# Causal attention inside a one-layer kernel: values one step later, the last two diagonal tiles in one step, evictions moved between the masks, two output products ahead of the last spreads

## The diff under test

- The values of a step are multiplied one step later: TensorE issues the scores of step n+2 before the values of step n-1. There are four `ap` buffers instead of three.
- The last two diagonal tiles of a pair (256 and 128 query columns) form one step: one exponential of 2 x 384 columns and one mask over both. A pair has 3, 7, 11 or 15 steps instead of 4, 8, 12 or 16.
- VectorE copies the output of pair p-1 between the first and the second mask of pair p, instead of at the end of its own pair, where an inversion could stand ahead of it.
- The first two output products stand between the spreads of pairs 24 to 27 and those of pairs 28 to 31, instead of behind all of them.
- For the room of the fourth buffer, `turn` shares its place with `g2b`, whose load moves from the first stage to the end of `att_sync`; VectorE waits for it at the start of `o_vector`.

```diff
-    head = [j for both in itertools.zip_longest(off[:4], diag) for j in both if j is not None]
-    return head + off[4:]
+    off, diag = [(j,) for j in range(4 * blk)], [(4 * blk,), (4 * blk + 1,), (4 * blk + 2, 4 * blk + 3)]
+    head = [j for both in itertools.zip_longest(off[:3], diag) for j in both if j is not None]
+    return head + off[3:]
...
     scores(0)
     scores(1)
-    for n, (p, j) in enumerate(STEPS):
-        blk, m, skip = p // 8, p % 8, skipped(p, j)
-        first, last = n == FIRST[p], n + 1 == FIRST[p + 1]
+    for n in range(len(STEPS) + 1):
         if n + 2 < len(STEPS):
             scores(n + 2)
-        if blk and n == FIRST[p] + 3:
-            spread(p - 8)
-        if j >= 4 * blk:
-            t.wait_ge(c.a_msk, 4 * p + j - 4 * blk + 1)
-        else:
-            t.wait_ge(c.a_exp, n + 1)
...
-    for p in range(NPAIR - 8, NPAIR):
+        if n:
+            p = STEPS[n - 1][0]
+            if p >= 8 and n - 1 == FIRST[p] + 3:
+                spread(p - 8)
+            values(n - 1)
+    for p in range(NPAIR - 8, NPAIR - 4):
         spread(p)
+    t.wait_ge(c.a_exp, len(STEPS))
+    t.wait_ge(c.p2_wld, 16)
+    for i in range(2):
+        out_product(t, c, i)
+    for p in range(NPAIR - 4, NPAIR):
+        spread(p)
...
-        if n >= 3:
-            a.wait_ge(c.a_pv, n - 2)
+        if n >= APN:
+            a.wait_ge(c.a_pv, n - APN + 1)
...
+    def leave(p):
+
+        v.wait_ge(c.a_pv, FIRST[p + 1])
+        if p >= 8:
+            v.wait_ge(c.a_ladd, 2 * (p - 7))
+        for o, bank in zip((c.aoa, c.aob), o_banks(c, p)):
+            v.tensor_copy(o[0:68, 512 * (p % 8):512 * (p % 8 + 1)],
+                          bank[0:68, 0:512]).then_inc(c.a_ev, 1)
+
     for p in range(NPAIR):
-        blk, m = p // 8, p % 8
         mask(p, 0)
+        if p:
+            leave(p - 1)
         mask(p, 1)
-        if blk:
+        if p >= 8:
             scale(p - 8)
         mask(p, 2)
-        mask(p, 3)
         if p >= 4 and p % 4 == 0:
             invert(p // 4 - 1)
-        v.wait_ge(c.a_pv, FIRST[p + 1])
-        if blk:
-            v.wait_ge(c.a_ladd, 2 * (p - 7))
-        for o, bank in zip((c.aoa, c.aob), o_banks(c, p)):
-            v.tensor_copy(o[0:68, 512 * m:512 * (m + 1)],
-                          bank[0:68, 0:512]).then_inc(c.a_ev, 1)
+    leave(NPAIR - 1)
```

More of the change, by code:

```diff
@@ L64, in late_sync @@
 def late_sync(s, c):
-    s.dma_start(c.g2b[:, :], c.D["g2b"].ap()).then_inc(c.s_gains, 16)
     s.dma_start(c.rcon[:, :], c.D["c_route"].ap()).then_inc(c.s_gains, 16)
@@ L659, in front_vector @@
     v.tensor_scalar_mul(c.p2nmub[:, :], c.fmu[:, :], -1.0).then_inc(c.f_mu, 1)
-    v.wait_ge(c.s_gains, 32)
 def front_scalar(a, c):
@@ L739, with key_steps, spans, width @@
 NPAIR = 32
-def key_tiles(p):
+APN = 4
+def key_steps(p):
     blk = p // 8
-    off, diag = list(range(4 * blk)), list(range(4 * blk, 4 * blk + 4))
-    head = [j for both in itertools.zip_longest(off[:4], diag) for j in both if j is not None]
-    return head + off[4:]
-STEPS = [(p, j) for p in range(NPAIR) for j in key_tiles(p)]
-FIRST = [STEPS.index((p, key_tiles(p)[0])) for p in range(NPAIR)] + [len(STEPS)]
+    off, diag = [(j,) for j in range(4 * blk)], [(4 * blk,), (4 * blk + 1,), (4 * blk + 2, 4 * blk + 3)]
+    head = [j for both in itertools.zip_longest(off[:3], diag) for j in both if j is not None]
+    return head + off[3:]
+STEPS = [(p, js) for p in range(NPAIR) for js in key_steps(p)]
+FIRST = [STEPS.index((p, key_steps(p)[0])) for p in range(NPAIR)] + [len(STEPS)]
 def skipped(p, j):
     return 128 * max(0, j - 4 * (p // 8))
+def spans(p, js):
+    place = 0
+    for j in js:
+        yield j, skipped(p, j), place
+        place += 512 - skipped(p, j)
+def width(p, js):
+    return sum(512 - skipped(p, j) for j in js)
 def o_banks(c, s):
@@ L769, in scores @@
     def scores(n):
-        p, j = STEPS[n]
-        blk, m, skip = p // 8, p % 8, skipped(p, j)
+        p, js = STEPS[n]
+        blk, m = p // 8, p % 8
         if n >= 2:
@@ L774, in scores, with values @@
         for r in range(2):
[L775 to L778, removed]
-        mm.then_inc(c.a_sc, 1)
+            for j, skip, o in spans(p, js):
+                mm = t.matmul((c.pA, c.pB)[n % 2][:, 512 * r + o:512 * (r + 1) + o - skip],
+                              kv[64 * r:64 * r + 64, m, j * 128:(j + 1) * 128],
+                              qv[64 * r:64 * r + 64, m, blk * 512 + skip:(blk + 1) * 512],
+                              start=True, stop=True)
+        mm.then_inc(c.a_sc, 1)
+    def values(n):
+        p, js = STEPS[n]
+        blk, m = p // 8, p % 8
+        first, last = n == FIRST[p], n + 1 == FIRST[p + 1]
+        if js[0] >= 4 * blk:
+            t.wait_ge(c.a_msk, 3 * p + js[0] - 4 * blk + 1)
+        else:
+            t.wait_ge(c.a_exp, n + 1)
+        if first and p >= 2:
+            t.wait_ge(c.a_ev, 2 * (p - 1))
+        if first and p >= 9:
+            t.wait_ge(c.a_mul, 2 * (p - 8))
+        for r, bank in enumerate(o_banks(c, p)):
+            for j, skip, o in spans(p, js):
+                mm = t.matmul(bank[0:68, skip:512], vv[:, j, 2 * m + r, 0:68],
+                              c.ap[n % APN][:, 512 * r + o:512 * (r + 1) + o - skip],
+                              start=first and j == js[0], stop=last and j == js[-1])
+        mm.then_inc(c.a_pv, 1)
     def spread(p):
@@ L794, in att_tensor @@
     scores(1)
-    for n, (p, j) in enumerate(STEPS):
-        blk, m, skip = p // 8, p % 8, skipped(p, j)
-        first, last = n == FIRST[p], n + 1 == FIRST[p + 1]
+    for n in range(len(STEPS) + 1):
         if n + 2 < len(STEPS):
             scores(n + 2)
-        if blk and n == FIRST[p] + 3:
-            spread(p - 8)
-        if j >= 4 * blk:
-            t.wait_ge(c.a_msk, 4 * p + j - 4 * blk + 1)
-        else:
-            t.wait_ge(c.a_exp, n + 1)
[L806 to L813, removed]
-    for p in range(NPAIR - 8, NPAIR):
+        if n:
[10 more added lines that the diff above has]
+    for p in range(NPAIR - 4, NPAIR):
         spread(p)
 def att_scalar(a, c):
-    for n, (p, j) in enumerate(STEPS):
-        w = 512 - skipped(p, j)
+    for n, (p, js) in enumerate(STEPS):
+        w = width(p, js)
         src = (c.pA, c.pB)[n % 2][:, :].rearrange("p (r t) -> p r t", t=512)
-        dst = c.ap[n % 3][:, :].rearrange("p (r t) -> p r t", t=512)
-        if n >= 3:
-            a.wait_ge(c.a_pv, n - 2)
+        dst = c.ap[n % APN][:, :].rearrange("p (r t) -> p r t", t=512)
+        if n >= APN:
+            a.wait_ge(c.a_pv, n - APN + 1)
         a.wait_ge(c.a_sc, n + 1)
@@ L831, in att_vector @@
     omv = c.p2omla[:, :].rearrange("p (m t) -> p m t", t=S)
-    tri = c.triu[:, :].unsqueeze(1).broadcast_to([128, 2, 128])
+    tri = c.triu[:, :].unsqueeze(1).unsqueeze(1)
     def scale(p):
@@ L842, in mask @@
     def mask(p, q):
-        n = STEPS.index((p, 4 * (p // 8) + q))
-        pv = c.ap[n % 3][:, :].rearrange("p (r t) -> p r t", t=512)[:, :, 0:128]
+        js = ((4 * (p // 8),), (4 * (p // 8) + 1,), (4 * (p // 8) + 2, 4 * (p // 8) + 3))[q]
+        n = STEPS.index((p, js))
+        pv = c.ap[n % APN][:, :].rearrange("p (r q t) -> p r q t", r=2, q=2)[:, :, 0:len(js), 0:128]
         v.wait_ge(c.a_exp, n + 1)
-        v.tensor_tensor(pv, pv, tri, OP.mult).then_inc(c.a_msk, 1)
+        v.tensor_tensor(pv, pv, tri.broadcast_to([128, 2, len(js), 128]),
+                        OP.mult).then_inc(c.a_msk, 1)
     def invert(g):
+        v.wait_ge(c.a_ladd, 8 * (g + 1))
+        if g >= 2:
+            v.wait_ge(c.a_bc, 8 * (g - 1))
         l, rl = c.al[g % 2], c.arl[g % 2]
-        v.wait_ge(c.a_ladd, 8 * (g + 1))
         v.reciprocal(l[64:68, :], l[64:68, :]).then_inc(c.a_rl, 1)
         v.wait_ge(c.a_rl, 2 * g + 1)
-        if g >= 2:
-            v.wait_ge(c.a_bc, 8 * (g - 1))
         v.tensor_copy(rl[64:68, :], l[64:68, :]).then_inc(c.a_rl, 1)
+    def leave(p):
[5 more added lines that the diff above has]
+                          bank[0:68, 0:512]).then_inc(c.a_ev, 1)
     for p in range(NPAIR):
-        blk, m = p // 8, p % 8
         mask(p, 0)
+        if p:
+            leave(p - 1)
         mask(p, 1)
-        if blk:
+        if p >= 8:
             scale(p - 8)
         mask(p, 2)
-        mask(p, 3)
         if p >= 4 and p % 4 == 0:
             invert(p // 4 - 1)
-        v.wait_ge(c.a_pv, FIRST[p + 1])
-        if blk:
-            v.wait_ge(c.a_ladd, 2 * (p - 7))
-        for o, bank in zip((c.aoa, c.aob), o_banks(c, p)):
-            v.tensor_copy(o[0:68, 512 * m:512 * (m + 1)],
-                          bank[0:68, 0:512]).then_inc(c.a_ev, 1)
+    leave(NPAIR - 1)
     for p in range(NPAIR - 8, NPAIR - 4):
@@ L899, in att_sync @@
             s.wait_ge(c.t_out, 16 * i)
-        s.dma_start_transpose(c.turn[:, :].rearrange("p (k t) -> p k t", t=128),
+        s.dma_start_transpose(c.turn.rearrange("p (k t) -> p k t", t=128),
```

(23 more changed lines are left out.)

## The computation

```python
def _mla(h, Wq, Wdkv, Wuk, Wuv, Wo):
    q = (h @ Wq).reshape(B, S, HEADS, hd)
    c = h @ Wdkv
    k = (c @ Wuk).reshape(B, S, HEADS, hd)
    v = (c @ Wuv).reshape(B, S, HEADS, hd)
    scores = jnp.einsum('bqhd,bkhd->bhqk', q, k) / jnp.sqrt(hd)
    causal = jnp.tril(jnp.ones((S, S), bool))
    a = jax.nn.softmax(jnp.where(causal, scores, -1e9), axis=-1)
    out = jnp.einsum('bhqk,bkhd->bqhd', a, v).reshape(B, S, D)
    return out @ Wo
...
x = x + _mla(_rmsnorm(x, g1), Wq, Wdkv, Wuk, Wuv, Wo)
x = x + _moe(_rmsnorm(x, g2), gate_w, w1, w2)
```

## Baseline

| what | value |
|---|---|
| time, median of 3 | 1668.22 us |
| profiled execution | 1669.44 us, span of the slowest core 1667.9 us |
| spans of the cores | 1642.2 to 1667.9 us |
| PE busy | 1395.7 us (84%) |
| DVE busy | 733.3 us (44%) |
| ACT busy | 587.3 us (35%) |
| POOL busy | 370.9 us (22%) |
| attention, first exponential to last values | about 458 to 831 us |
| last values to first output product | 831 to 853.6 us |

### One profiled run, no edit

One profiled execution on the slowest core, in us unless ns is written; L12 is line 12 of the kernel. 1 busy time (PEld: TensorE's weight loads), 2 busy tenths in 40 slices (PEclk: granted clock), 3 DMA queues, 4 the chain that ended last, 5 costly groups with the idle time before them and its releaser, 6 DMA issues.

```text
span 1667.9 us, 24618 instructions; the slowest of 8 cores (1642.2 to 1667.9 us)
## 1 busy us (share of the span) xinstructions
PE 1395.7 (84%) x7697; PEld 617.6 (37%) x7697; DVE 733.3 (44%) x1210; ACT 587.3 (35%) x740; POOL 370.9 (22%) x450
## 2 busy tenths in 40 slices
PE   3778899999967788888868429999999999999476
PEld 1234445544312222222224215445544554454122
DVE  3356766647655655334277511212221222123556
ACT  2122222212245678899814212122212221222211
POOL 5113322248542212201114420000000000006320
PEclk9789899999957889999979759999999999999788
DMA  9845326389999999890059979997999998928796
GB/s 205 148 99 116 74 51 97 75 124 133 139 134 229 224 149 132 135 138 6 2 147 257 210 154 180 185 195 150 185 190 181 196 192 155 206 93 297 247 313 249
DMA packets 160245, 266.42 MB, mean 160 GB/s; under 512 B 70496, under 2 KB 78048, under 8 KB 160096
## 3 DMA queue, kind: packets, MB, share of 16 engines
q0 software_dynamic: 49504, 124.53, 41.5%
q1 hardware_dynamic: 110592, 139.91, 37.8%
HBM read 231.33 MB, written 100.40 MB: 199 GB/s over the span
## 4 chain that ended last, share of the span: by engine, by line
PE 66%; DVE 10%; DMA 10%; issue 7%; ACT 4%; POOL 1%; SPq 1%; DVEq 0%; ACTq 0%; POOLq 0%; PEldq 0%
PE ps L1461 15%; PE pA L1429 8%; PE pB L1429 7%; PE pA L235 5%; PE pA L285 4%; PE ps L811 4%; ACT ap L826 3%; DMA p4x<-x 3%; PE pA L775 3%; PE pA L239 3%; DMA h_sp<-oh 2%; PE pB L775 2%; PE pw L811 2%; DVE ap L846 2%; PE pA L300 2%
## 5 line engine op out<-in xcount | busy, mean ns | idle before, releaser
L1461 PE MATMUL ps<-p3w,mhT 128*128 128x512 bf16 x1152 | 254.5, 379 | 1.9 <-issue 1.9
L826 ACT ACTIVATE ap<-pA,p2nmub 128x1024 bf16<-128x1024 f32 (+1 forms) x160 | 176.3, 1102 | 62.4 <-PE pA L775 57.4
L1587 DVE TENSOR_SCALAR my<-ps,mgate 128x512 f32<-128x512 f32 x78 | 58.3, 750 | 309.8 <-PE ps L1461 308.0
L235 PE MATMUL pA<-fxT,fw 128*128 128x512 bf16 x512 | 134.3, 421 | 33.5 <-ACT flq L256 14.6
L1461 PEld LDWEIGHTS ps<-p3w,mhT 128*128 128x128 bf16 x1152 | 111.0, 98 | 129.6 <-issue 2.0
L811 PE MATMUL ps<-ap,p2vaug 128*68 128x512 bf16 (+1 forms) x320 | 123.7, 387 | 38.9 <-DVE ap L846 37.8
L1548 ACT ACTIVATE mh<-pA 128x512 bf16<-128x512 f32 x78 | 46.2, 597 | 305.2 <-PE pA L1429 296.2
L826 ACT ACTIVATE ap<-pB,p2nmub 128x1024 bf16<-128x1024 f32 (+3 forms) x160 | 142.2, 889 | 22.3 <-PE pB L775 21.9
L1429 PE MATMUL pA<-p3w,mxT 128*128 128x512 bf16 x576 | 132.0, 383 | 3.9 <-PEq L1484 3.9
L1429 PE MATMUL pB<-p3w,mxT 128*128 128x512 bf16 x576 | 130.2, 379 | 0.5 <-issue 0.5
L1573 DVE COPY mhT<-pt 128x1024 bf16<-128x1024 bf16 x39 | 26.9, 690 | 151.1 <-PE pt L1441 143.7
(11 more groups left out here) (240 smaller groups left out, 2211.5 us busy)
## 6 DMA issues: line engine op xcount, KB each, us to landing
p3w<-w POOLq DMA_DIRECT2D x15, 4096.0 KB, 44.2
hbuf<-zero SPq DMA_DIRECT2D x8, 4377.5 KB, 34.9
ybuf<-my SPq DMA_DIRECT2D x36, 512.0 KB, 8.7
ybuf<-zero POOLq DMA_DIRECT2D x1, 11776.0 KB, 131.5
mx<-hbuf SPq DMA_DIRECT2D x36, 257.5 KB, 7.8
fx<-x SPq DMA_DIRECT2D x16, 512.0 KB, 7.8
oxn<-x SPq DMA_DIRECT2D x16, 512.0 KB, 10.5
h_sp<-oh SPq DMA_DIRECT2D x16, 512.0 KB, 15.1
```

The lines of the kernel that those rows point to most:

```text
L235: m = t.matmul(bank, wv[:, n // 8, k, 128 * m0:128 * (m0 + 1)], xv[:, k, :], start=(k == 0), stop=(k == DK - 1))
L826: a.activation(dst[:, :, 0:w], src[:, :, 0:w], AF.Exp, bias=c.p2nmub[:, p % 8:p % 8 + 1]).then_inc(c.a_exp, 1)
L1461: m = t.matmul(c.ps(4 + sl), c.mhT[:, 128 * k:128 * (k + 1)], c.p3w2[:, o:o + 512], start=(k == 0), stop=(k == 15))
L1587: v.tensor_scalar_mul(c.my[n % 2][:, sl * 512:(sl + 1) * 512], c.ps(4 + sl), c.mgate[n % 2][:, :]).then_inc(c.m_yev, 1)
```

## A guess before measuring

Attention lies whole on the path, with ACT busy 291.5 of about 373 us and idle 82; gains 24 + 22 + 12 + 4 = 62 us take 1668 to 1606 us, range 1584 to 1638.

## On the chip

Run time went down by 3.5%.

The changed kernel took 1611.88 us and the kernel before 1669.76 us, each the median of 4 runs. One run of each was in the chip's slower state (1731.23 and 1781.78 us); without these two the medians are 1608.96 and 1668.22 us, and their ratio is 0.9645 with a 95% interval of 0.9599 to 0.9691, faster by 3.1 to 4.0%. The profiled execution took 1606.09 us, the fastest of the four, with a span of 1604.5 us on its slowest core, 63.4 us under the span before.

What follows compares the result with a forecast made beforehand.

Steps and rivals of the forecast that it cites:

- the pairs of the last two blocks: Attention, last two blocks: diagonal head no longer stops ACT, 1.5 us x 16 pairs, 24 us, merged step included.
- the stops at five inversions: Attention: mask directly follows VectorE's inversion, ACT runs two steps further; 4 us at each of five, some low clock, together 22 us.
- the short pairs of the first two blocks: Attention, first two blocks: about 1.5 us x 16 lost, 12 counted because copies, masks and GpSimd's sums still share them.
- behind the last values: Tail after attention: the 22.5 us stay, but VectorE no longer waits 4.9 us for the first output product: 4 us.
- the main mechanism: Attention: ACT idles 82 us for scores standing in TensorE's fixed order behind values awaiting a mask; the change cuts these waits.
- most of the 0.47 us of a 256-column exponential stays: Merged diagonal step: a 256-column exponential cost 0.47 us, most stays as columns; counted within the 24 us.
- The forecast's rival: Masks stretch beside GpSimd, inversions wait for sums; only last block and tail gain, some 20 us: 1648 us; within 2% 0.13.
- Its stretched masks: Rival's part in attention: copies between masks run while GpSimd adds, so the second mask stretches and delays the values.
- the next stage's loads: Stage behind attention: its loads are triggered by its own events and shift with it; no size given.

## Looking back

### Why the prediction was right, and which terms were not

The forecast was 1606 us, faster, by four gains that sum to 62 us: 24 us from the pairs of the last two blocks, 22 from the stops at five inversions, 12 from the short pairs of the first two blocks, and 4 behind the last values. The median was 1611.88 us, and the profiled spans differ by 63.4 us. The direction and the main mechanism held, ACT waiting less for scores behind masked values. Inside the sum two terms were far off, one too small by about 17 us and one too large by about 15. That the total came within 2 us of the profiled difference is luck.

**The main cause, as far as the traces show it: ACT waited less for scores.** Attention went from 373.0 to 316.8 us, and 46.1 of these 56.1 us are idle time of ACT, which fell from 81.5 to 35.3 us. Before, every pair stopped at its diagonal. These are TensorE's and then ACT's rows of the kernel before at the diagonal of the last pair; the brackets are idle time before the instruction and what ended it.

```profile
817.41 0.38 PE L811 MATMUL ps<-ap,p2vaug 128*68 128x512 bf16 x1 [0.40 <-DVE ap L846]
...
819.90 0.32 PE L811 MATMUL ps<-ap,p2vaug 128*68 128x384 bf16 x1 [0.27 <-DVE ap L846]
820.06 0.32 PE L811 MATMUL pt<-ap,p2vaug 128*68 128x384 bf16 x1
820.32 0.39 PE L775 MATMUL pA<-p2qT,p2kT 64*128 64x512 bf16 x2
```
```profile
819.44 0.68 ACT L826 ACTIVATE ap<-pB,p2nmub 128x512 bf16<-128x512 f32 x1
820.81 1.11 ACT L826 ACTIVATE ap<-pA,p2nmub 128x1024 bf16<-128x1024 f32 x1 [0.69 <-PE pA L775]
```

The second diagonal tile's values wait for their mask until 819.90, the next scores stand behind them in TensorE's order until 820.32, and ACT, done at 820.12, waits until 820.81. That mask was late for a reason of its own. VectorE's rows of the same moment, kernel before:

```profile
815.78 0.69 DVE L872 COPY aoa<-pw 68x512 f32<-68x512 f32 x1 [9.28 <-PE ps L811]
816.39 0.68 DVE L872 COPY aob<-ps 68x512 f32<-68x512 f32 x1
816.98 0.28 DVE L846 TENSOR_TENSOR ap<-ap,triu 128x256 bf16<-128x256 bf16 x1
818.42 1.33 DVE L846 TENSOR_TENSOR ap<-ap,triu 128x256 bf16<-128x256 bf16 x1 [1.16 <-ACT ap L826]
```

The first mask stands directly behind the copies. The second took 1.33 us where the first took 0.28; GpSimd was adding the sums from 818.35 to 819.61 us. The page "SBUF — State Buffer" of the Trainium skill, section "SBUF: two separate sides", says that a VectorE operation with two SBUF inputs and a GpSimd operation that reads SBUF exclude each other for a whole instruction; the trace agrees, since the mask has two SBUF inputs and ended 0.14 us after GpSimd's addition. The other way round it was GpSimd that took longer: the first mask fell into the addition before (816.67 to 818.38), kept its 0.28 us, and that addition took 1.71 us instead of 1.26. By the records that addition had begun 0.31 us ahead of the mask, so which of the two holds the other up is not read from the order of their starts. In the changed kernel the same diagonal reads so, VectorE first and then TensorE:

```profile
761.34 0.29 DVE L876 TENSOR_TENSOR ap<-ap,triu 128x256 bf16<-128x256 bf16 x1 [9.38 <-ACT ap L854]
761.55 0.68 DVE L895 COPY aoa<-pw 68x512 f32<-68x512 f32 x1
762.15 0.68 DVE L895 COPY aob<-ps 68x512 f32<-68x512 f32 x1
763.14 0.71 DVE L876 TENSOR_TENSOR ap<-ap,triu 128x256 bf16<-128x256 bf16 x1 [0.31 <-ACT ap L854]
```
```profile
762.71 0.41 PE L809 MATMUL ps<-ap,p2vaug 128*68 128x512 bf16 x1
...
765.05 0.35 PE L809 MATMUL ps<-ap,p2vaug 128*68 128x384 bf16 x1
...
767.01 0.33 PE L809 MATMUL ps<-ap,p2vaug 128*68 128x256 bf16 x2 [0.25 <-DVE ap L876]
```

The first mask is done at 761.63 and its values start at 762.71; the second is done at 763.85, after 0.71 us beside GpSimd's addition, and its values start at 765.05. So these masks are 1.1 and 1.2 us ahead of TensorE, about one step of 1.0 us, where before TensorE stood waiting for both. Only the merged mask, which stands behind the two scalings, is still waited for (0.25 us). ACT's one stop at this diagonal is 0.15 us, at 765.99, for scores that stand behind two spreads.

**What the traces do not separate.** Three things came together: the slack of the later values, the earlier place of the first mask on VectorE, and the merged step. How much of the 46.1 us each of them gave was argued and not tested, since no kernel with one part undone was run. Four readings narrow it.

- In the last block the pair in which an inversion stood took 16.2 us before, like the others, and still 9.7 us were gained in that block. So the copies behind an inversion are not what cost time there.
- In the two pairs behind these inversions GpSimd copied sums instead of adding them, and the second mask took 0.29 us instead of 1.33. Those pairs took 16.0 us. So the long mask cost a pair of the last block about 0.2 us.
- In the first block the order on VectorE did hold up the first mask. In its second pair the exponential was done at 463.79, VectorE then made the two copies (464.03 to 465.32), the mask started at 465.24, and TensorE stood still for 1.33 us until 465.66. More slack or another order could each have shortened that.
- The merged step took away a stop that no mask explains. Before, in every pair of the last three blocks, ACT waited at least 0.27 us behind the short exponential of the last tile, for scores that TensorE could only start when the exponential two steps earlier was done. TensorE's row and then ACT's, kernel before:

```profile
822.07 0.39 PE L775 MATMUL pA<-p2qT,p2kT 64*128 64x512 bf16 x2 [0.16 <-ACT ap L826]
```
```profile
821.83 0.47 ACT L826 ACTIVATE ap<-pB,p2nmub 128x256 bf16<-128x256 f32 x1
822.56 1.11 ACT L826 ACTIVATE ap<-pA,p2nmub 128x1024 bf16<-128x1024 f32 x1 [0.27 <-PE pA L775]
```

In the last block ACT's busy time fell by 0.37 us a pair. With the 0.27 us this makes 0.64 us of the 1.2 us that a pair gained. By this reading about half of the gain there goes with the merged step, and the slack and the order of VectorE share the rest.

**The last two blocks' pairs: forecast 24 us, measured about 20.** The forecast took 1.5 us a pair, from 16.2 us down to the 14.7 that ACT's steps fill. Pairs of the last block went from 16.2 to 15.0 us in the mean (the block's length over eight), by 1.2, and those of the third block without an inversion from 12.2 to 10.9, by 1.3. The forecast also said that most of the 0.47 us of a 256-column exponential stays when it is merged. More than half of it went: exponentials of 0.69 and 0.47 us became one of 0.90, and ACT's busy time fell by 10.0 us over all 32 pairs, 0.3 us each.

**The short pairs of the first two blocks: forecast 12 us, measured about 29.** In the first block a pair without an inversion went from 5.4 to 3.1 us, 2.3 each, and in the second from 8.65 to 7.33, 1.3 each (times 8 pairs: 18.3 and 10.5). The forecast put 1.5 us on each and counted half, because copies, masks and GpSimd's sums share those pairs. They do, but before, ACT also waited 1.4 to 2.1 us for the scores of the last diagonal tile in six of the eight pairs of the first block, and 0.3 to 0.9 us more at the start of the next pair; in an ordinary pair of the second block its waits add up to 1.4 to 2.2 us. Part of it is the clock: before, TensorE stood 1.3 to 1.5 us at a mask in most pairs of the first block and its 512-column matmuls behind such a stop mostly took 0.61 us instead of 0.38, and the block's granted clock rose with the change from 0.57 to 0.71. This is the term that was too small.

**The inversions: forecast 22 us, measured about 7.** This is the step that failed: how far an inversion's stop shrinks. The reasoning was that a mask now follows an inversion directly and that ACT may run two steps further, so that each of five would give back 4 us and some of the low clock. Over the ordinary pairs of its block, a pair with an inversion cost an extra 6.5 us in the first block, 8.3 in each of two in the second and 4.8 in each of two in the third before; it costs 9.9, 6.8 and 0.9 now. That is 3.4 us lost once, 1.5 us gained twice and 3.9 us gained twice. The ordinary pairs include those right behind a stop, which are slower (8.6 and 7.7 us in the second block of the changed kernel, the rest 6.9), so a few us lie between this term and the one above by the way of counting. Only in the third block, with more steps behind each inversion, did it nearly vanish; in the last it had cost nothing before either. VectorE and then ACT in the first and second block of the changed kernel:

```profile
477.61 6.54 DVE L885 RECIPROCAL al<-al 4x1024 f32<-4x1024 f32 x1 [2.45 <-POOL al L961]
484.25 0.68 DVE L887 CAST arl<-al 4x1024 bf16<-4x1024 f32 x1
484.97 0.29 DVE L876 TENSOR_TENSOR ap<-ap,triu 128x256 bf16<-128x256 bf16 x1
```
```profile
487.18 0.90 ACT L854 ACTIVATE ap<-pB,p2nmub 128x768 bf16<-128x768 f32 x1 [9.43 <-PE pB L789]
...
510.36 0.90 ACT L854 ACTIVATE ap<-pA,p2nmub 128x768 bf16<-128x768 f32 x1 [5.36 <-PE pA L789]
```

The reciprocal itself is as long as before (6.54 us). In the second block ACT's stop went from 7.06 us to 5.36, by 1.7 us and not 4; the extra step and the copies that no longer stand between inversion and mask are in it together. In the first block it grew, from 8.09 to 9.43 us, because the copies of pair p-1 now stand inside pair p, so the fourth pair's sums are not ready when the inversion comes and VectorE first waits 2.45 us for GpSimd. The forecast's rival, in which masks stretch beside GpSimd and inversions wait for sums so that only some 20 us are gained, had named that wait; it came true in the first block alone. Its stretched masks came true too, but in the last block TensorE reached them late enough. After each stop the clock was still low, as the 0.53 to 0.63 us matmuls behind the stops show, and the second block's granted clock did not move (0.83 and 0.83).

**The tail: forecast 4 us, measured 5.2.** The two early products ran from 780.98 to 790.23 us, under the last inversion (782.75 to 789.29), and the first addition no longer waits for one:

```profile
780.98 5.80 PE L995 MATMUL pA<-p2w,p2qT 128*128 128x512 bf16 x16
786.61 3.62 PE L995 MATMUL pB<-p2w,p2qT 128*128 128x512 bf16 x16
790.44 0.37 PE L822 MATMUL ps<-arl,sel 4*64 4x512 bf16 x1 [0.21 <-issue]
```
```profile
797.60 0.69 DVE L1080 TENSOR_TENSOR oh<-oxn,pA 128x512 f32<-128x512 f32 x1 [0.17 <-DVE oxn L1072]
```

Its wait for a product was 4.9 us before; it is 0.17 now, for VectorE's own operation just ahead.

**What came behind was carried over.** The forecast said that the next stage's loads follow its own events and shift with it. The first expert matmul came 60.8 us earlier (993.7 to 932.9), of the 61.6 us that had been gained by the first addition, so 0.8 us were lost there. The load of `g2b` (the gains of the second norm, moved behind the transposes for the room of the fourth buffer) was issued at 737.9 us and took 31.8 us to land, before the last values at 774.9 us.

### What to carry to other kernels

When an engine with a fixed order serves two others, look at its waits one by one and ask whether the consumer could be issued one step later. In the last pair here, masks that TensorE had waited for were done 1.1 and 1.2 us ahead of their use. Read the pairs that a long stop touches apart from those it does not: here the extra step, with the new order, took 1.7 us out of a stop of 7.1 us, but nearly all of the short stops in the last block. Look also for waits that no mask explains, such as the 0.27 us behind a step that is too short for the next scores to be ready. Before moving a copy later, check who feeds on it, since this move made one inversion wait 2.45 us for its sums.

### What the runs showed of the hardware that was not expected

- The same mask took 0.29 us undisturbed and 1.33 us when it began 0.07 us into an addition of GpSimd; the profile counts the difference as busy time of VectorE. The copies from PSUM beside such additions stayed at 0.68 us.
- After the stop of 9.1 us (its wait for the mask, first block) TensorE's granted clock was 0.50, the lower of its two levels (1.2 GHz), from 485.60 until 491.75 us. Its 512-column matmuls took 0.61 to 0.64 us there, where they take 0.38 to 0.41 at the full clock. Behind the two stops of 5.04 us in the second block it was 0.50 from 508.78 to 519 and from 545.28 to 553 us.
- In the tail, two short idle times of 1.7 and 1.0 us were followed by spreads of 0.37 and then 0.60 us. The first output product then took 5.8 us at a granted clock of 0.61, and the second 3.6 us at 1.00.
- The reciprocal of 4 x 1024 values took 6.54 us all 16 times, where a cast of the same shape took 0.68 us.
